# Attention and mixture-of-experts block: the expert's pieces placed first among the tasks of their rounds

### What is the reference?

```python
xn = _layernorm(x)
# attention: h = 16, hd = 8, s = 512
qk = xn @ qk_w + qk_b;  q, k = split(qk);  v = xn @ v_w
attn = softmax(where(causal, q @ k.T / sqrt(hd), neg))
new_attn = resid_gain * attn + skip_gain * eye - centre_gain * uniform
s = (new_attn @ v) @ cproj_w
# expert layer: T = 2048 tokens, E = 16, C = 160 slots each, hidden size 512
probs = softmax(xn @ gate_w.T);  expert = argmax(probs)
dispatch = first C tokens of each expert
h = relu(dispatch[e] @ w1[e]);  expert_out[e] = h @ w2[e]
g = silu(probs[expert] * expert_out, back at the token's row)
x = x + s * g
```

### What does the change do?

The block that places `hid`, `res` and `resT` is moved up, without a change in itself, from behind nearly all other calls of `place` to a point ahead of most of them. The stage and round of every task stay as they were; within a round the expert's tasks now stand ahead of the clearing and filling of buffers, projections (`qk`, `qk_mid`, `qk_low`, `place`), prefix sums (`prefix`, `cum`), `weigh`, `maxT`, `copy_o` and `oT` of that round. `split` and `slotT` stay ahead of them. The order in which the two shared banks are given out follows.

```diff
@@ -104,6 +104,16 @@
     place("slots_load", 0, 1, 1)
     for i in range(SB // 4):
         place("slotT", i, 1 + (i + 3) // ROUNDS, (i + 3) % ROUNDS)
+    ffn = [(1, 4)] + [(stage, turn) for stage in range(2, K) for turn in (1, 3, 4)]
+    turned = 0
+    for e in range(E):
+        place("hid", (e, 0), *ffn[2 * e])
+        place("hid", (e, 1), *ffn[2 * e])
+        place("res", e, *ffn[2 * e + 1])
+        while turned < SB // 4 and (turned + 1) * 4 * P <= (e + 1) * CAP:
+            stage, turn = ffn[2 * e + 1]
+            place("resT", turned, stage, turn + 1)
+            turned += 1
     place("clear", 0, 2, 3)
     for b in range(2, B):
         place("fill", b, 2 * b - 3, 3)
@@ -134,16 +144,6 @@
     for kb, stage, turn in ((0, K - 1, 3), (1, K - 1, 4), (3, K - 1, 4), (2, K, 0)):
         place("weigh", (K - 1, kb), stage, turn)
     place("copy_o", K - 1, K, 0)
-    ffn = [(1, 4)] + [(stage, turn) for stage in range(2, K) for turn in (1, 3, 4)]
-    turned = 0
-    for e in range(E):
-        place("hid", (e, 0), *ffn[2 * e])
-        place("hid", (e, 1), *ffn[2 * e])
-        place("res", e, *ffn[2 * e + 1])
-        while turned < SB // 4 and (turned + 1) * 4 * P <= (e + 1) * CAP:
-            stage, turn = ffn[2 * e + 1]
-            place("resT", turned, stage, turn + 1)
-            turned += 1
     stage, turn = ffn[2 * E - 1]
     for t in range(NT):
         place("gather", t, stage, turn + 3 + t // 2)
```

### What did one profiled run look like?

One profiled execution on the slowest core, in us unless ns is written; L12 is line 12 of the kernel. 1 busy time (PEld: TensorE's weight loads), 2 busy tenths in 40 slices (PEclk: granted clock), 3 DMA queues, 4 the chain that ended last, 5 costly groups with the idle time before them and its releaser, 6 DMA issues.

```text
span 238.7 us, 4987 instructions
## 1 busy us (share of the span) xinstructions
PE 206.5 (87%) x1764; PEld 117.8 (49%) x1766; DVE 185.7 (78%) x581; ACT 140.8 (59%) x276; POOL 102.0 (43%) x141
## 2 busy tenths in 40 slices
PE   5878588669589997999899979998999899988981
PEld 1445323123346664565656554656575564445561
DVE  5993859886656886989788877898789788995474
ACT  3565013555286775756667668657667656578850
POOL 7025267488381518431523134313431315777123
PEclk9999759976999999999999999999999999999999
DMA  5889201720912114493323233941230001212005
GB/s 163 276 205 276 67 33 55 179 68 23 266 46 87 46 50 134 110 242 92 91 66 80 83 106 103 233 140 57 51 120 0 5 0 49 56 49 57 24 28 148
DMA packets 28906, 23.66 MB, mean 99 GB/s; under 512 B 2657, under 2 KB 25778, under 8 KB 28850
## 3 DMA queue, kind: packets, MB, share of 16 engines
q1 hardware_dynamic: 27824, 21.26, 33.8%
q0 software_dynamic: 1024, 2.07, 3.0%
q10 hardware_dynamic: 34, 0.01, 0.0%
HBM read 13.40 MB, written 4.72 MB: 76 GB/s over the span
## 4 chain that ended last, share of the span: by engine, by line
PE 63%; DVE 12%; issue 8%; POOL 7%; DMA 5%; ACT 2%; SPq 1%; POOLq 0%; DVEq 0%; ACTq 0%
PE o_bank L941 15%; PE s_bank L900 10%; PE mi_bank L996 8%; PE mi_bank L986 7%; PE s_bank L800 5%; POOL slot_rows L575 5%; PE s_bank L872 3%; PE mi_bank L976 2%; DMA slot_sb<-slot_rows 2%; PE mi_bank L785 2%; DVE s_bank L1139 2%; DMA stack<-mx_rows 2%; DVE xn L1127 1%; PE mi_bank L959 1%; PE mi_bank L970 1%
## 5 line engine op out<-in xcount | busy, mean ns | idle before, releaser
L720 ACT ACTIVATE probs<-s_bank 128x512 f32<-128x512 f32 x160 | 86.5, 594 | 33.4 <-PE s_bank L900 27.9
L1139 DVE CUSTOM_DVE_ANT_0 s_bank<-s_bank,causal 128x512 f32<-128x512 f32 (+1 forms) x128 | 77.9, 642 | 20.2 <-PE s_bank L800 19.9
L616 POOL TENSOR_SCALAR_AFFINE_SELECT probs<-probs 128x512 f32<-128x512 f32 x52 | 32.5, 636 | 87.8 <-ACT probs L720 87.8
L800 PE MATMUL s_bank<-stack 64*128 64x512 bf16 (+3 forms) x256 | 55.0, 314 | 3.7 <-DVE mx L1139 3.1
L900 PE MATMUL s_bank<-stack 64*128 64x128 bf16 (+3 forms) x256 | 48.4, 304 | 4.1 <-DMA stack<-mx_rows 2.0
L941 PE MATMUL o_bank<-probs,v_aug 128*9 128x256 f32 (+3 forms) x512 | 41.1, 441 | 0.0
L1143 DVE TENSOR_REDUCE mx<-s_bank 128x2 f32<-128x256 f32 (+1 forms) x64 | 32.7, 553 | 1.2 <-PE s_bank L872 1.2
L900 PEld LDWEIGHTS s_bank<-stack 64*128 64x128 bf16 x256 | 15.2, 95 | 30.9 <-ACT probs L720 16.7
L800 PEld LDWEIGHTS s_bank<-stack 64*128 64x128 bf16 x256 | 19.6, 96 | 15.6 <-DVE mx L1139 8.2
L986 PE MATMUL mi_bank<-slot_xT,w_sb 128*128 128x160 f32 x128 | 21.2, 305 | 6.0 <-DVE onorm L1270 3.5
L986 PEld LDWEIGHTS mi_bank<-slot_xT,w_sb 128*128 128x128 f32 x128 | 18.0, 190 | 7.6 <-issue 4.0
(11 more groups left out here) (139 smaller groups left out, 271.1 us busy)
## 6 DMA issues: line engine op xcount, KB each, us to landing
w_sb<-in_L_ffn_w SPq DMA_DIRECT2D x32, 256.0 KB, 3.3
stack<-parts SPq DMA_DIRECT2D x24, 256.0 KB, 4.3
slot_sb<-slot_rows SPq DMA_DIRECT2D x5, 256.0 KB, 5.9
result_rows<-slot_sb SPq DMA_DIRECT2D x5, 256.0 KB, 2.3
x_sb<-in_L_attn_x SPq DMA_DIRECT2D x4, 256.0 KB, 4.5
out<-w_sb SPq DMA_DIRECT2D x3, 256.0 KB, 2.3
stack<-mx_rows SPq DMA_DIRECT2D x32, 6.0 KB
slot_rows<-in_L_attn_x SPq DMA_DIRECT2D x1, 256.0 KB, 7.2
```

The costliest lines, as they stand in the source:

```text
L616: nc.gpsimd.affine_select(out=v, in_=v, compare_op=ALU.is_ge, fill=0.0, base=0, pattern=[[0, G], [1, P]], channel_multiplier=-1).then_inc( ...
L720: nc.scalar.activation(probs[:, k % 2, S2_ITEMS[at], :], scores_bank(n)[:, :], ACT.Exp, scale=SCALE).then_inc(s2_free, 1)
L800: mm = nc.tensor.matmul(pt[:, j * w:(j + 1) * w] if len(blocks) > 1 else pt[:, 0:w], stack[rows, b, g * GP + j, 0, qt * P:(qt + 1) * P], s ...
L1139: nc.vector.tensor_tensor_reduce(bank, bank, causal[:, S - w:S], 1.0, NEG, ALU.add, ALU.max, mx[:, k % 2, half, j, qt:qt + 1]).then_inc(s1 ...
```

### How long did it take before?

| what | value |
|---|---|
| median of 3 runs | 240.97 us (238.83 to 242.95) |
| profiled execution, its own time | 240.47 us |
| span of its profile | 238.7 us |
| TensorE matmul busy | 206.5 us (87%) |
| VectorE busy | 185.7 us (78%) |
| ScalarE busy | 140.8 us (59%) |
| GpSimd busy | 102.0 us (43%) |
| chain that ended last | PE 63%, DVE 12%, issue 8%, POOL 7%, DMA 5%, ACT 2% |

### What did the forecast say?

TensorE was taken to set the pace in stages 1 to 12. Terms of -6.1, +1.8 and +5.4 us gave +1.1 us, less about 1 us for catching up: no visible change, 241.0 us, range 237.5 to 245.0.

### What happened to the run time?

Slower: a run takes 3.5% more time than it did.

The kernel after takes 248.22 us (median; 247.56 to 251.2) against 240.96 us before: the ratio is 1.0354, with a 95% interval of 1.0252 to 1.0456. It is slower by 3.5%, about 8.5 us. One execution of the kernel before, 242.95 us, was in a slower state of the chip and is left out of the ratio, which is one of means, so it lies above the ratio of the two medians, 1.030. The profiled execution of after is the longest of these, 251.2 us with a span of 249.5 us.

The account below looks back on a forecast made before the run.

Parts of the forecast that it names:

- the last round: Last round of odd stages: 6.1 us of TensorE waits go, 1.8 us of waits for ScalarE's copy come.
- the transposes of results: Round 2 of five stages: TensorE idles for VectorE's copy of the last result ahead of the products with values, +5.4 us.
- the credit for the last round: Odd stages' last round: hidden pieces no longer wait for VectorE's normalisation (3.5 us) or behind a projection (2.6 us), -6.1 us.
- The allowance for catching up: Across the stages: some new TensorE idle time lets VectorE catch up and saves later waits, about 1 us off.
- The way to a slower time: Next stages' scores: later copies and row maxima delay them, every new wait paid in full, 246.5 us; slower by over 2%: 0.13.

### Why was the prediction wrong?

The forecast was no change, 241.0 us with a range up to 245.0; the kernel took 248.22 us, 3.5% more. The main cause is two reorderings outside the last round of each stage. Moving the block of `place` calls put the transposes of results ahead of the products with the values in round 2, and it put six DMA issues of SyncE behind a weight load that waits, so that the row maxima's DMA went out late. With the transposes of results moved alone the kernel was 2.2% slower (245.44 us), and with the order of the DMA issues changed alone 2.8% slower (246.49 us). Which of the two weighs more is not settled, since their intervals overlap. With those two put back in the kernel after, it was 1.6% slower (243.15 us) instead of 3.5%. With the last round alone changed it was only 1.1% slower (242.55 us).

The forecast added up three terms, and the runs measured each alone: the last round -4.3 us against +2.6 us measured, the transposes of results +5.4 us against +5.2 us, and the DMA issues, which were put at nothing, +6.6 us.

**The step that failed: the DMA queue was left out of the sum.** The prediction followed TensorE, VectorE and ScalarE, but not SyncE, which walks the same list. An expert's weight load waits on SyncE for an earlier expert's result. The move put the six placements of query and key parts of the next batch behind that wait, and they take 5.1 us to issue. The row maxima, which the next stage's first scores need, are issued behind them all and behind a store of results: at 108.30 us in the kernel after, 3.4 us after they were ready, against 1.0 us in the kernel before. TensorE's waits for that DMA rose from 2.0 to 6.8 us; with the placements alone put back they fell to 3.0 us. With the placements alone moved, all else as before, they were 6.7 us, and two new waits of 2.04 and 2.50 us cover the 4.2 us that the profiled execution lost. The Trainium skill, "DMA: Bandwidth & Descriptors", section "Anatomy of one DMA — SWDGE (gpsimd) path", says of DMAs issued from GpSimd that a semaphore wait is taken on the sequencer that issues, ahead of the dispatch. The trace of SyncE's DMAs agrees: in the kernel after SyncE issued nothing from 93.28 to 100.81 us, then the two weight loads, and the placements right behind them at 101.73 us; with the placements put ahead of the weight loads they started at 95.65 us.

**The second step that failed: the credit for the last round.** The prediction took off 6.1 us for TensorE's waits on VectorE's normalisation and on the projection's remainder, and both rows did go. It put +1.8 us in their place, for the attention transpose that waits for ScalarE's copy; that was 1.2 us, in five waits of 0.24 us, and TensorE's weight loads had 0.6 us of it before. So nearly all of the 6.1 us should have shown with the last round alone changed, and +2.6 us was measured. The prediction did say that VectorE's lateness would give part back, but gave it no size, and it was more than the whole. With the last round alone changed, VectorE stood idle 6.9 us until the attention transpose was there (2.4 before). It then had to normalise it before it could go on to the next row maxima. TensorE's wait for the row maxima rose from 3.1 to 6.5 us, and that of its weight loads for the scores from 8.2 to 16.6 us. So the wait was moved rather than removed. This is how the traces read; no run moved the attention transpose alone.

**The transposes of results were read rightly.** The prediction put 5.4 us on five waits of TensorE for VectorE's copy of the last result. Moved alone, the transposes made five such waits of 5.3 us in all, and the kernel was slower by 5.2 us. In the full change these waits are 3.6 us: in stage 4 TensorE was ready for the transpose 2.1 us later than with the transposes moved alone, the copy only 1.3 us later.

**The allowance for catching up was partly right, and for the wrong pairs.** The prediction took off 1 us because VectorE would catch up in TensorE's idle time. The last round, the transposes and the DMA order cost 2.6, 5.2 and 6.6 us alone, 14.4 us together, and the full change 8.5 us: the delays do overlap, by about 6 us, though each of these figures is uncertain by 1 us or more. The waits for the result's copy shrank from 5.3 to 3.6 us, and those for the maxima's DMA in stages 5 and 9 from 4.5 to 3.7 us; the rest of the overlap is not assigned. But this is overlap between new delays, not a gain against the old time.

The way to a slower time that the prediction named, later row maxima and every wait paid in full, had 246.5 us and a chance of 0.13. Its direction and its victim, the next stage's scores, were right. Later copies are a part of it at most: the larger delay of the row maxima was their place behind six placements in SyncE's program, in stages 4 and 8.

### What carries over to other kernels?

A list that all engines walk has one more reader than the compute engines: follow every queue that issues DMAs through the new order, and look for what now stands behind an issue that waits. A wait that a reordering removes from the busiest engine is a gain only if the engine that was waited for is not then made to wait itself, so find what it does next and who needs that: here 6.1 us of waits went and the kernel was 2.6 us slower. When a block of calls is moved, list every round and every kind of task whose order changes, not only the one that the move is named for.

### What did the runs show of the hardware?

The clock of TensorE behind a wait, in the kernel after. The columns are the stretch, its length, the busy time with the number of instructions, the granted clock, the DMA engines' share and GB/s:

```profile
110.00:112.00 2.00, 0.27 (x3) 1.00 1.10 265
112.00:114.00 2.00, 1.45 (x8) 0.59 0.64 200
114.00:116.00 2.00, 2.00 (x15) 0.55 0.01 2
116.00:118.00 2.00, 2.00 (x20) 1.00 0.00 0
```

TensorE waited 2.27 us for the row maxima's DMA, and the granted clock then fell to its lower level, 1.2 GHz of 2.4, for most of 112 to 116 us: a score matmul of 512 columns took 0.60 us (L900 at 112.55) against 0.39 us at 124.31. From the share not granted, 2 x 0.41 + 2 x 0.45, an estimate is 1.7 us of full-speed time lost. In the kernel with only the order of the DMA issues changed, waits of 2.04 and 2.50 us were followed by a granted clock of 1.00 throughout, so such a wait does not always bring it. The Trainium skill, "TensorE: Matmul & The Clock Gate", section "What's actually happening", describes a clock that is throttled by default and released by activity; the fall behind the wait, and the return to 1.00 by 116 us of busy work, agree.
